# A 1x1 convolution over 392 columns in one piece, and weight parts written for 128 partitions by SyncE

## The chip, the cores and the metric

The kernel runs on the 8 cores of one Trainium2 chip, each with 4 of the 32 images. The time is the device time of the slowest core in microseconds (us); the median of the runs shown is 239.67 us.

## The reference

```
x = x + conv3x3(sign(gn(x)), sign(w)) * scale        # gn: GroupNorm, 32 groups
xn = gn(x)
r  = relu(bn(conv1x1(xn, w_reduce)))                 # 64 channels -> 16
ker = conv1x1(r, w_span)                             # 16 -> 7*7 taps for each of 16 groups, each pixel
out = x + sum over the 7x7 taps of xn(shifted) * ker # involution, 4 channels to a group
```

x has the shape (32, 64, 56, 56) in float32; the weights of the 1x1 convolutions are weight-normalised.

## The kernel before, in words

Each core works on two pairs of images (`PAIRS`, p = 0 and 1); a pair has 2 x 64 = 128 partitions (image and channel). In a first stage, for each pair: the mean over x, the signs (ScalarE), the 3x3 convolution on TensorE in 7 rows of 448 columns (`conv_row`, `paired_row`), its addition to x on VectorE (`add_conv`), the statistics, and the normalised image `xn`. Then the pair is turned around: `transposes(p, k)` does four quarters, k = 0 to 3, each of eight transposes of `xn` into a bank of PSUM. ScalarE's `high(p, k)` copies a quarter to `parts` as float16 (the high part), VectorE's `low(p, k)` subtracts that from the bank and stores the remainder (the low part). The two, and the high part once more as a third level, are written to DRAM (`parts_dram`, named D in the code): `parts_out` writes two levels from SyncE, `high_out` the third from ScalarE's queue. A partition of `parts` has 8 KB for each level, so that a quarter has 2 KB in a row.

From D the patches are loaded. A pair is worked off in E = 7 steps of 8 units (UNITS = 56), and step e needs `load_patches(e)`, two loads of 960 KB by SyncE. For the first three steps the rows come from the partitions 0 to 61 of `parts` alone. In the kernel before, the quarters of pair 0 are therefore written for the partitions below NEAR = 64 first (semaphore `d_near`), steps 0 to 2 wait for these alone, and the rest is written behind them (`d_written[0]`): the high parts by ScalarE after its four quarters, the low parts by SyncE after it has issued the loads of steps 0 to 2. For pair 1 everything is written for 128 partitions, two quarters at a time.

A unit (`taps` at L860 on TensorE) is 8 matmuls of 448 columns into a bank; VectorE multiplies the bank by the ReLU of the 1x1 convolution (`product`, L1184), GpSimd adds the halves (`folded`, L587), and TensorE adds up the folds of four units (`sums`, L906) and a bias (`bias`, L890) in two other banks. Each engine's stream is written out by hand. What stands between the units is set by tables of unit numbers: `T_AT` for the transposes of pair 1, `RED_AT` for its 1x1 convolution, `OUTPUTS_AT` for the outputs of earlier steps.

The 1x1 convolution (`reduce` at L845, with `relu` at L658) has 392 columns for each pair of images and each of eight positions. The kernel before does it in two pieces k of 196 columns; a piece is 32 matmuls (the trace counts 64, since one in float32 is two) from 64 partitions of `xn` into 32 partitions of a bank; the columns of `xn` are read with a stride of eight words, and in the inner step of 512 bytes. Then ScalarE does four ReLUs of 64 partitions, which release the bank.

Three banks of PSUM (`Ybank`) go round among convolution rows, transposes, reductions, units and outputs. `turns()` lists their users in the order of TensorE, user i has the bank i % 3, and TensorE waits before user i until user i - 3 has been read (`read_by`):

```
i = TURN[kind, p, k]
if i >= 3:
    pe.wait_ge(*read_by(*TURNS[i - 3]))
```

On VectorE, `product(p, 0)` waits for all ReLUs of the pair.

## Time and profile before

| | us |
|---|---|
| median of 3 runs | 239.67 (239.55 to 241.8) |
| the profiled execution, its own time | 240.01 |
| its span, first to last instruction, core 3 (slowest) | 238.2 |
| spans of the 8 cores | 233.4 to 238.2 |
| TensorE busy | 218.5 |
| VectorE busy | 179.2 |
| GpSimd busy | 139.5 |
| ScalarE busy | 62.9 |

The rows further below are of core 3, where no other is named. PE is TensorE's matmuls, DVE is VectorE, ACT ScalarE, POOL GpSimd, SPq and ACTq the DMA-issuing instructions of SyncE and ScalarE. In rows of a timeline stand: start in the span (us), duration (us), engine, line and operation, output<-input, shape, count; in brackets the idle time of the engine ahead of the first of them, and what ended it.

### The profile page before, as it was taken

Reading aid. Unit: us, or ns where it says so; the run is one execution under the profiler, and the core shown is the slowest. Engines: PE = TensorE matmul, PEld = TensorE weight load, DVE = VectorE, ACT = ScalarE, POOL = GpSimd, SP = SyncE. Lnnn points to the kernel's source line nnn. Section 1 sums busy time; section 2 is a strip of 40 time slices with the busy share of each in tenths; the row PEclk is TensorE's granted clock in tenths of the full one; section 3 lists DMA queues with packets and bytes.
Section 4 is the critical chain, followed back from the end, with each engine's and each line's share of the span. In section 5 each row is a group of like instructions: output and inputs, shape, how many; then the busy total and the mean of one; then the engine's idle time right before and its main releaser. Section 6 shows DMA issues by size and latency. Waiting matters only on the chain.

```text
span 238.2 us, 5327 instructions; the slowest of 8 cores (233.4 to 238.2 us)
## 1 busy us (share of the span) xinstructions
PE 218.5 (92%) x2219; PEld 104.0 (44%) x2219; DVE 179.2 (75%) x230; ACT 62.9 (26%) x72; POOL 139.5 (59%) x160
## 2 busy tenths in 40 slices
PE   7759999995898889999999999999999999999882
PEld 3324457751343334445534434444434444434441
DVE  2495889943489978886178788788887889987934
ACT  2252667264000852123330101101011510151050
POOL 5045024000366777773578989989989875697600
PEclk9967999999799999999999999999999999999995
DMA  5992083929994995999999988969859223163232
GB/s 104 269 302 60 15 189 75 243 80 302 324 332 172 228 329 191 276 301 303 309 304 240 307 250 209 334 155 306 220 213 330 80 77 80 58 254 77 41 154 117
DMA packets 14520, 48.88 MB, mean 205 GB/s; under 512 B 1726, under 2 KB 7279, under 8 KB 14319
## 3 DMA queue, kind: packets, MB, share of 16 engines
q1 hardware_dynamic: 8400, 40.48, 55.2%
q10 hardware_dynamic: 6096, 8.06, 13.1%
q8 instruction: 17, 0.28, 0.5%
q14 instruction: 7, 0.06, 0.1%
HBM read 34.87 MB, written 12.48 MB: 199 GB/s over the span
## 4 chain that ended last, share of the span: by engine, by line
POOL 41%; PE 19%; issue 14%; DMA 14%; DVE 5%; ACT 4%; SPq 1%; ACTq 1%; POOLq 0%; DVEq 0%
POOL folded L587 41%; PE ybank L776 6%; PE ybank L875 5%; DMA patches<-parts_dram 4%; DMA xs<-x_dram 3%; DMA parts_dram<-parts 3%; DVE prod L1184 2%; PE obank L890 2%; ACT parts L650 2%; DMA sums_dram<-osb 2%; DMA signs<-sums_dram 2%; PE obank L776 1%; ACT blocks L709 1%; PE obank L906 1%; PE ybank L955 1%
## 5 line engine op out<-in xcount | busy, mean ns | idle before, releaser
L587 POOL TENSOR_TENSOR folded<-prod 128x448 f32<-128x448 f32 x111 | 125.9, 1155 | 61.6 <-DVE prod L1184 61.6
L1184 DVE TENSOR_TENSOR prod<-ybank,relu 128x896 f32<-128x896 f32 x112 | 118.1, 1087 | 29.9 <-PE ybank L875 27.2
L875 PE MATMUL ybank<-patches,wspan 120*64 120x448 f16 x896 | 98.1, 358 | 6.8 <-DMA patches<-parts_dram 4.0
L875 PEld LDWEIGHTS ybank<-patches,wspan 120*64 120x64 f16 x896 | 45.4, 110 | 62.7 <-DVE prod L1184 21.5
L681 ACT ACTIVATE osb<-obank,alpha 128x448 f32<-128x448 f32 x13 | 8.3, 635 | 93.3 <-PE obank L906 93.3
L890 PE MATMUL obank<-patches,wbias 120*32 120x448 f16 x448 | 27.1, 363 | 0.0
L906 PE MATMUL obank<-folded,esum 128*32 128x448 f32 x222 | 26.8, 551 | 0.0
L776 PE MATMUL ybank<-signs,convw 128*128 128x448 bf16 x63 | 14.9, 405 | 2.2 <-ACT signs L621 2.2
L890 PEld LDWEIGHTS obank<-patches,wbias 120*32 120x32 f16 x448 | 9.5, 97 | 15.2 <-issue 10.8
L666 ACT ACTIVATE relu<-ybank,red_bias,red_scale 64x392 f32<-64x392 f32 x16 | 12.2, 761 | 13.9 <-PE ybank L856 13.5
L856 PE MATMUL ybank<-xn,wred 64*32 64x196 f32 x256 | 14.6, 588 | 0.6 <-ACT relu L666 0.6
L1198 DVE TENSOR_TENSOR xs<-ybank,xs 128x896 f32<-128x896 f32 (+3 forms) x7 | 12.0, 1720 | 2.4 <-PE ybank L955 2.4
L1171 DVE TENSOR_TENSOR parts<-ybank,parts 128x1024 f16<-128x1024 f32 x8 | 10.1, 1261 | 3.2 <-ACT parts L650 3.2
L709 ACT ACTIVATE blocks<-signs 112x2048 f32<-112x2048 f32 (+5 forms) x6 | 9.9, 1689 | 8.7 <-DMA signs<-sums_dram 7.9
L856 PEld LDWEIGHTS ybank<-xn,wred 64*32 64x32 f32 x256 | 10.1, 123 | 3.6 <-issue 1.6
L579 POOL TENSOR_SCALAR xn<-xs,small 128x448 f32<-128x448 f32 (+2 forms) x3 | 4.2, 1406 | 12.7 <-DVE small L1134 12.7
L914 PE MATMUL obank<-wbias 128*128 128x448 f16 x37 | 10.1, 447 | 1.3 <-POOL wbias L513 1.3
L1085 DVE TENSOR_REDUCE rowsums<-xs 128x14 f32<-128x784 f32 x8 | 7.8, 969 | 4.5 <-DMA xs<-x_dram 4.2
L776 PEld LDWEIGHTS ybank<-signs,convw 128*128 128x128 bf16 x63 | 6.7, 108 | 10.0 <-issue 5.4
L650 ACT ACTIVATE parts<-ybank 128x1024 f16<-128x1024 f32 x8 | 8.2, 1024 | 10.5 <-PE ybank L841 9.4
L621 ACT ACTIVATE signs<-xs,small 128x896 bf16<-128x896 f32 (+3 forms) x10 | 7.3, 809 | 12.0 <-DVE small L1093 12.0
L841 PE MATMUL ybank<-ident,xn 128*128 128x128 f32 x64 | 8.4, 278 | 1.1 <-ACT xn L639 1.0
(117 smaller groups left out, 129.8 us busy)
## 6 DMA issues: line engine op xcount, KB each, us to landing
patches<-parts_dram SPq DMA_DIRECT2D x28, 960.0 KB, 10.1
xs<-x_dram SPq DMA_DIRECT2D x8, 392.0 KB, 8.8
parts_dram<-parts SPq DMA_DIRECT2D x3, 1024.0 KB, 8.6
sums_dram<-osb ACTq DMA_DIRECT2D x13, 224.0 KB, 5.2
signs<-sums_dram ACTq DMA_DIRECT2D x13, 224.0 KB, 4.9
out_dram<-xs SPq DMA_DIRECT2D x2, 896.0 KB, 3.6
parts_dram<-parts ACTq DMA_DIRECT2D x3, 512.0 KB, 6.8
blocks<-signs SPq DMA_DIRECT2D x4, 290.0 KB, 4.7
```

The source lines that it names most:

```text
L587: pool.tensor_tensor(folded[:, u % 8, :], prod[:, u % 2, 0, :], prod[:, u % 2, 1, :], ALU.add).then_inc(fold_done, 1)
L650: act.activation(Ev[:, 0, k], bank("t", p, k)[:].rearrange("m y n -> m (y n)"), ACT.Copy).then_inc(high_done, 1)
L666: act.activation(to[:, :, JN // 2 * k:JN // 2 * (k + 1)], bank("red", p, k)[src, :, 0:JN // 2], ACT.Relu, bias=red_bias[src], scale=red_sc ...
L709: act.activation(to, rows, ACT.Copy).then_inc(arranged, 1)
L776: mm = pe.matmul(conv_bank(p, row)[:, 0:CW], convw[:, tap, :], sgn[:, p, CR * row + dh:CR * row + dh + CR, dw:dw + W], start=(tap == 0), s ...
L856: mm = pe.matmul(bank("red", p, k)[to:to + 32, b, 0:JN // 2], wred[C * b:C * (b + 1), h, px, :], rhs.rearrange("p y x -> p x y"), start=(p ...
L875: mm = pe.matmul(bank("unit", p, n)[64 * t:64 * t + 64, h, 0:N], wspan[0:ROWS, stack, 2 * gp + t, h, :], of_group(e, stack, 2 * gp + t), s ...
L890: pe.matmul(Obank[e % 2][32 * t:32 * t + 32, 0:N], wbias[0:ROWS, stack, 4 * t + i, :], of_group(e, stack, 4 * t + i), start=(stack == 0 an ...
L906: mm = pe.matmul(Obank[e % 2][32 * (gp // 2):32 * (gp // 2) + 32, 0:N], esum[:, 16 - 16 * (gp % 2):48 - 16 * (gp % 2)], term, start=False, ...
L914: pe.matmul(at[:, 0:448], wbias[:, 0, 0:4, :].rearrange("k a n -> k (a n)"), wbias[:, 0, 0:14, :].rearrange("k a n -> k (a n)"), start=Tru ...
L1184: dve.tensor_tensor(prod[:, u % 2].rearrange("m h (n c) -> m h n c", c=GC), bank("unit", p, n)[:, :, 0:N].rearrange("m h (n c) -> m h n c" ...
L1198: dve.tensor_tensor(rows, bank("out", group, k)[:, :, 0:PY * blocks * width].rearrange("p i (r x) -> p i r x", x=width), rows, ALU.add).th ...
```

## The change

The quarters of pair 0 are written for all 128 partitions, high part and low parts, by SyncE, and every load of pair 0 waits for all of it (`d_written[0]`); ScalarE issues no write for pair 0. VectorE does `low(0, 0)` ahead of `add_conv(1, 0, 1)`, and `add_conv(1, 1, 2)` behind all low parts. TensorE does the four quarters of transposes of pair 0 in a row. The 1x1 convolution is one piece of 392 columns: `reduce(0, 0)` ahead of `paired_row(4)`, that of pair 1 behind unit 34 instead of two pieces behind units 29 and 31, and the ReLU works on 392 columns of both images at once, four instructions instead of eight.

```diff
-NEAR, NEAR_STEPS = 64, 3
-NEAR_WRITE, DWRITE = 16 * 2 * TURNED, (16 * 2, 16 * 4)
+DWRITE = (16 * 2 * TURNED, 16 * 4)
...
-RED_AT = {29: 0, 31: 1}
+RED_AT = {34: 0}
...
-    order += [("t", 0, k) for k in range(4)] + [("sel", 0, 2), ("sel", 0, 3), ("bsel", 0, 0), ("red", 0, 0), ("red", 0, 1)]
+    order += [("t", 0, k) for k in range(4)] + [("sel", 0, 2), ("sel", 0, 3), ("bsel", 0, 0), ("red", 0, 0)]
...
-                    "red": (r_done, 8 * p + 4 * (k + 1)),
+                    "red": (r_done, 4 * (p + 1)),
...
-            def parts_out(p, k, many, done, first=0, last=128):
+            def parts_out(p, k, many, done):
...
-                sp.dma_start(D[p, first:last, 0:2, at], parts[first:last, :, at]).then_inc(done, 16)
+                sp.dma_start(D[p, :, 0:2, at], parts[:, :, at]).then_inc(done, 16)
+
+            def high_out(p, k, many, done):
+
+                sp.wait_ge(high_done, 4 * p + k + many)
+                at = slice(1024 * k, 1024 * (k + many))
+                sp.dma_start(D[p, :, 2, at], parts[:, 0, at]).then_inc(done, 16)
...
-                if e < NEAR_STEPS:
-                    sp.wait_ge(d_near, NEAR_WRITE)
-                else:
-                    sp.wait_ge(d_written[e // E], DWRITE[e // E])
+                sp.wait_ge(d_written[e // E], DWRITE[e // E])
...
             for k in range(4):
-                parts_out(0, k, 1, d_near, 0, NEAR)
+                high_out(0, k, 1, d_written[0])
+                parts_out(0, k, 1, d_written[0])
...
-                    if e == 0:
-                        parts_out(0, 0, 4, d_written[0], NEAR)
...
-                        act.activation(to[:, :, JN // 2 * k:JN // 2 * (k + 1)], bank("red", p, k)[src, :, 0:JN // 2],
+                        act.activation(to, bank("red", p, k)[src, :, 0:JN],
...
-                high_out(0, k, 1, d_near, 0, NEAR)
-            high_out(0, 0, 4, d_written[0], NEAR)
             weights(2)
-            for b in range(2):
-                relu(0, b)
+            relu(0, 0)
...
-                                rhs = xn4[C * b:C * (b + 1), cy:cy + JY, left:left + W // 2 - PX + 1:PX, yp]
-                                mm = pe.matmul(bank("red", p, k)[to:to + 32, b, 0:JN // 2], wred[C * b:C * (b + 1), h, px, :],
+                                rhs = xn4[C * b:C * (b + 1), cy:cy + JY, left:left + W - PX + 1:PX, yp]
+                                mm = pe.matmul(bank("red", p, k)[to:to + 32, b, 0:JN], wred[C * b:C * (b + 1), h, px, :],
...
-            for k in range(3):
+            for k in range(4):
                 transposes(0, k)
-            paired_row(2, range(0, 4))
-            transposes(0, 3)
-            paired_row(2, range(4, 5))
+            paired_row(2, range(0, 5))
...
             reduce(0, 0)
             paired_row(4)
-            reduce(0, 1)
...
+            low(0, 0)
             add_conv(1, 0, 1)
+            for k in range(1, 4):
+                low(0, k)
             add_conv(1, 1, 2)
-            for k in range(4):
-                low(0, k)
```

SyncE's queue around the writes of pair 0 (`parts_dram`) and the loads of the patches, before and after:

```order
12 DMA parts_dram<-parts 64x2x1024 x4
13 DMA patches<-parts_dram 128x1x3840 x6
14 DMA parts_dram<-parts 64x8192
15 DMA patches<-parts_dram 128x1x3840 x4
16 DMA parts_dram<-parts 128x2x2048
17 DMA patches<-parts_dram 128x1x3840 x2
```

```order
16 L426 DMA parts_dram<-parts 128x1024
17 L420 DMA parts_dram<-parts 128x2x1024
18 L426 DMA parts_dram<-parts 128x1024
19 L420 DMA parts_dram<-parts 128x2x1024
20 L444 DMA patches<-parts_dram 128x1x3840 x10
21 L420 DMA parts_dram<-parts 128x2x2048
```

The rows 12 to 15 of the changed queue are two more pairs like 16 and 17. Four writes of 64 partitions became eight of 128, and the write between the loads of steps 2 and 3 is gone.

VectorE's stream between the normalised image (L1140, after L1132) and the weights (`wspan`); L1171, after L1163, is `low`, and L1104, after L1096, is `add_conv`:

```order
50 L1140 TENSOR_SCALAR xn<-xs,small 128x8x56 x2
51 L1104 SCALAR_TENSOR_TENSOR xs<-obank,scale,xs 128x448 x2
52 L1171 TENSOR_TENSOR parts<-ybank,parts 128x1024 x4
53 L1104 SCALAR_TENSOR_TENSOR xs<-obank,scale,xs 128x448
54 L1067 CAST wspan<-ybank 128x2x64x8
```

```order
50 L1132 TENSOR_SCALAR xn<-xs,small 128x8x56 x2
51 L1163 TENSOR_TENSOR parts<-ybank,parts 128x1024
52 L1096 SCALAR_TENSOR_TENSOR xs<-obank,scale,xs 128x448
53 L1163 TENSOR_TENSOR parts<-ybank,parts 128x1024 x3
54 L1096 SCALAR_TENSOR_TENSOR xs<-obank,scale,xs 128x448 x2
55 L1059 CAST wspan<-ybank 128x2x64x8
```

One low part moved ahead of both convolution rows, and the second row moved behind all low parts.

TensorE's stream from the bias behind unit 29 on (units are L875, after L870, eight matmuls each; the bias L890, after L885; the sums L906, after L901; the reduction L856, after L851):

```order
120 L890 MATMUL obank<-patches,wbias 32x448 x16
121 L856 MATMUL ybank<-xn,wred 32x196 x32
122 L875 MATMUL ybank<-patches,wspan 64x448 x16
123 L906 MATMUL obank<-folded,esum 32x448 x4
124 L856 MATMUL ybank<-xn,wred 32x196 x32
125 L875 MATMUL ybank<-patches,wspan 64x448 x16
126 L890 MATMUL obank<-patches,wbias 32x448 x16
127 L875 MATMUL ybank<-patches,wspan 64x448 x16
```

```order
117 L885 MATMUL obank<-patches,wbias 32x448 x16
118 L870 MATMUL ybank<-patches,wspan 64x448 x16
119 L901 MATMUL obank<-folded,esum 32x448 x4
120 L870 MATMUL ybank<-patches,wspan 64x448 x16
121 L885 MATMUL obank<-patches,wbias 32x448 x16
122 L870 MATMUL ybank<-patches,wspan 64x448 x8
123 L851 MATMUL ybank<-xn,wred 32x392 x32
124 L870 MATMUL ybank<-patches,wspan 64x448 x8
125 L901 MATMUL obank<-folded,esum 32x448 x4
126 L870 MATMUL ybank<-patches,wspan 64x448 x16
127 L885 MATMUL obank<-patches,wbias 32x448 x16
```

Two pieces, behind units 29 and 31, became one behind unit 34, with as many matmuls as one piece had and twice the columns.

## Rows read from the trace of the kernel before

**Rows 1.** The chain that ended last, in order of time: start, us, what.
```profile
43.50 6.50 DMA parts_dram<-parts
50.01 0.56 SPq L443
```

**Rows 2.** Timeline of all engines, 36 to 44 us.
```profile
36.48 1.02 ACT L650 ACTIVATE parts<-ybank 128x1024 f16<-128x1024 f32 x1
36.75 1.26 DVE L1104 SCALAR_TENSOR_TENSOR xs<-obank,scale,xs 128x448 f32<-128x448 f32 x2
37.53 0.49 ACTq L656 DMA_DIRECT2D parts_dram<-parts  x1
37.94 2.42 DVE L1171 TENSOR_TENSOR parts<-ybank,parts 128x1024 f16<-128x1024 f32 x2
...
39.17 4.90 SPq L422 DMA_DIRECT2D parts_dram<-parts  x4
```

**Rows 3.** Windows: us, busy PE, PEld, DVE, ACT, POOL, PEclk, DMA share, GB/s.
```profile
41.00:44.00 3.00, 3.00 (x24) 1.59 (x23) 2.67 (x4) 1.38 (x2) 0.00 (x0) 1.00 0.98 214
44.00:47.00 3.00, 3.00 (x74) 2.44 (x76) 2.84 (x12) 0.67 (x1) 0.00 (x0) 1.00 1.03 261
47.00:50.00 3.00, 3.00 (x46) 1.48 (x30) 2.13 (x4) 1.05 (x2) 0.00 (x0) 1.00 0.46 130
```

**Rows 4.** DMA queues at 41:43, 108:110, 219:220 us: packets, MB, share of 16 engines.
```profile
q1 hardware_dynamic: 225, 0.43, 97.5%
...
q10 hardware_dynamic: 316, 0.59, 87.6%
...
q10 hardware_dynamic: 133, 0.22, 56.8%
```

**Rows 5.** Timeline of PE, the first units of pair 0.
```profile
60.66 2.30 PE L875 MATMUL ybank<-patches,wspan 120*64 120x448 f16 x16 [4.02 <-DMA patches<-parts_dram]
...
64.50 3.46 PE L875 MATMUL ybank<-patches,wspan 120*64 120x448 f16 x32
```

**Rows 6.** The same two rows on core 2.
```profile
57.45 1.70 PE L875 MATMUL ybank<-patches,wspan 120*64 120x448 f16 x16 [1.95 <-DMA patches<-parts_dram]
...
59.95 3.22 PE L875 MATMUL ybank<-patches,wspan 120*64 120x448 f16 x32
```

**Rows 7.** Window behind TensorE's restart, core 3, columns as in rows 3.
```profile
61.50:65.00 3.50, 3.50 (x30) 1.26 (x28) 2.72 (x3) 0.00 (x0) 1.96 (x2) 0.52 1.05 320
```

**Rows 8.** Timeline of PE around the two reductions of pair 1.
```profile
107.30 3.43 PE L856 MATMUL ybank<-xn,wred 64*32 64x196 f32 x64
110.66 1.70 PE L875 MATMUL ybank<-patches,wspan 120*64 120x448 f16 x16
...
113.82 3.79 PE L856 MATMUL ybank<-xn,wred 64*32 64x196 f32 x64 [0.57 <-ACT relu L666]
117.55 1.70 PE L875 MATMUL ybank<-patches,wspan 120*64 120x448 f16 x16
...
120.61 1.70 PE L875 MATMUL ybank<-patches,wspan 120*64 120x448 f16 x16 [0.49 <-ACT relu L666]
...
125.64 0.57 PE L875 MATMUL ybank<-patches,wspan 120*64 120x448 f16 x4
```

**Rows 9.** Timeline of ACT, the ReLUs behind the first reduction.
```profile
110.85 2.92 ACT L666 ACTIVATE relu<-ybank,red_bias,red_scale 64x392 f32<-64x392 f32 x4 [4.17 <-PE ybank L856]
```

**Rows 10.** Timeline of DVE around the two reductions.
```profile
108.18 1.12 DVE L1184 TENSOR_TENSOR prod<-ybank,relu 128x896 f32<-128x896 f32 x1
...
118.53 2.09 DVE L1184 TENSOR_TENSOR prod<-ybank,relu 128x896 f32<-128x896 f32 x2 [4.80 <-PE ybank L875]
```

**Rows 11.** The page's costliest groups: line, operation, count, busy, mean ns, idle before.
```profile
L906 PE MATMUL obank<-folded,esum 128*32 128x448 f32 x222 | 26.8, 551 | 0.0
...
L856 PE MATMUL ybank<-xn,wred 64*32 64x196 f32 x256 | 14.6, 588 | 0.6 <-ACT relu L666 0.6
```

**Rows 12.** Timeline of ACT, the root of pair 0.
```profile
32.89 0.20 ACT L627 ACTIVATE small<-small 128x1 f32<-128x1 f32 x1
```

More of the change, by code:

```diff
@@ L249, in build @@
         low_done = sem("low_done")
-        d_near = sem("d_near")
         d_written = [sem(f"d_written{p}") for p in range(PAIRS)]
@@ L647, in high, with high_out @@
                 if p > 0:
-                    act.wait_ge(d_near, NEAR_WRITE)
                     act.wait_ge(d_written[p - 1], DWRITE[p - 1])
                 act.activation(Ev[:, 0, k], bank("t", p, k)[:].rearrange("m y n -> m (y n)"), ACT.Copy).then_inc(high_done, 1)
-            def high_out(p, k, many, done, first=0, last=128):
+            def high_out(p, k, many, done):
                 act.wait_ge(high_done, 4 * p + k + many)
                 at = slice(1024 * k, 1024 * (k + many))
-                act.dma_start(D[p, first:last, 2, at], parts[first:last, 0, at]).then_inc(done, 16)
+                act.dma_start(D[p, :, 2, at], parts[:, 0, at]).then_inc(done, 16)
             def relu(p, k):
-                act.wait_ge(r_ready, 2 * p + k + 1)
+                act.wait_ge(r_ready, p + 1)
                 for t in range(2):
@@ L851, in reduce @@
                         for dy in range(PY):
-                            to, left = 64 * h + 32 * dy, PAD + px + W // 2 * k
+                            to, left = 64 * h + 32 * dy, PAD + px
                             cy, yp = (dy + PAD) // 2, (dy + PAD) % 2
                             for b in range(2):
-                                rhs = xn4[C * b:C * (b + 1), cy:cy + JY, left:left + W // 2 - PX + 1:PX, yp]
-                                mm = pe.matmul(bank("red", p, k)[to:to + 32, b, 0:JN // 2], wred[C * b:C * (b + 1), h, px, :],
+                                rhs = xn4[C * b:C * (b + 1), cy:cy + JY, left:left + W - PX + 1:PX, yp]
+                                mm = pe.matmul(bank("red", p, k)[to:to + 32, b, 0:JN], wred[C * b:C * (b + 1), h, px, :],
                                                rhs.rearrange("p y x -> p x y"), start=(px == 0), stop=(px == PX - 1))
@@ L1179, in product @@
                 if n == 0:
-                    dve.wait_ge(r_done, 8 * (p + 1))
+                    dve.wait_ge(r_done, 4 * (p + 1))
                 if u >= 2:
```

## The prediction

> **What bounds the kernel now.** I read the chain that ended last first. In the middle of the span it is GpSimd's folds, fed by VectorE and TensorE at the same pace, and the change leaves that loop alone. Ahead of it stands one long serial piece: the last low part is ready at 43.5, its write into DRAM has landed at 50.01, and only then SyncE issues the first patch load [rows 1]. TensorE had run out of work 4.02 us before that load landed, at 60.66 [rows 5]. So whatever moves the landing at 50.01 moves everything behind it, one for one. In the timeline of the first transposes I then read who feeds the writes: ScalarE makes a high part in 1.02 us and issues its write itself in 0.49, VectorE starts the first low part only behind two convolution rows, at 37.94, and SyncE issues the low writes from 39.17 [rows 2]. The windows show that the DMA engines are full from 41 to 47 and half empty from 47 to 50 [rows 3]: the writes wait for bandwidth, not for SyncE. The second place is the 1x1 convolution of the second pair, which stands between the units: GpSimd, VectorE and TensorE have no slack there, and VectorE starves behind it [rows 8, 10].
>
> **The writes of pair 0.** Before, four quarters of 64 partitions (1.57 MB in all) must land before load 0; the other 64 partitions' high parts (0.52 MB, ScalarE's queue) run among them, and their low parts follow later. After, all 128 partitions must land: 3.15 MB, all on SyncE's queue, in 1,536 packets of 2 KB. Twice the bytes, so the price of a byte decides. I take it from the DMA queues' rows, as share times 16 engines times the window over the MB: writes from partitions 0 to 63 alone cost 0.975 x 32 / 0.43 = 72.6 engine-us per MB; writes from 128 partitions under load from all cores cost 0.876 x 32 / 0.59 = 47.5; and 128 partitions with nothing beside them 0.568 x 16 / 0.22 = 41.3 [rows 4]. The packets are of nearly the same size in the three (2 KB, about 1.9 KB, 1.8 KB), so it is the number of partitions that differs, not the packet. I take 47.5, since all cores write here at once.
> The Trainium skill has a rule for this (SBUF — State Buffer, Door 1: The DMA port swizzle): partitions 0 to 63 reach only 8 of the 16 ports through which DMA enters. By its figures (16 ports of 32 bytes at 850 MHz) eight give an estimate of 218 GB/s, and the trace agrees with 214 GB/s at a share of 0.98 [rows 3].
>
> Now the times. In the after kernel ScalarE issues nothing, so its high parts follow each other as transposes come: 36.48, 37.55, 38.6 and, with the fourth transpose waiting for the first low part's bank, 39.95. VectorE does the first low part ahead of the convolution rows: 37.55 to 38.8, one row to 39.45, then three low parts of 1.2 to 43.05; before, the last ended at 43.5. SyncE issues a high and a low write per quarter at about 0.6 each, eight in all, the last at about 43.1 to 43.75. The first high quarter (0.26 MB) goes out alone in the gap; the other 2.88 MB flow from 38.85 plus some 1.35 us (before: issue 39.17, SyncE's queue filling at about 40.5), so from 40.2. At 47.5 they take 2.88 x 47.5 / 16 = 8.6, to 48.8. The same sum for before: 1.44 MB at 72.6 and 0.52 MB at 47.5 are 8.1 us, from 40.2 to 48.3, and the landing came at 50.01, a tail of 1.7. So after: 48.8 + 1.7 = 50.5, **+0.4 us** rounded down. Bounds: at 41.3 per MB 49.3 (-0.7); at 72.6 per MB 40.2 + 13.1 + 1.7 = 55.0 (+5.0).
>
> What else moves there. TensorE does all four transposes ahead of the third paired row; that row's successor waits for a convolution row which VectorE now adds behind all low parts (43.75, where TensorE arrives at about 43.3). All of it ends around 56.9 instead of 56.6, and the ReLUs at about 57.7, both under the wait that ends at 60.66 [rows 5]: no cost. That cover is at least 3 us. The far low write, 1.05 MB behind load 2, disappears, so load 3 no longer waits for it; unit 24 needs load 3 long after, so nothing is gained. The clock: TensorE restarts after 4.02 us of idling, and its granted clock is 0.52 from 61.5 to 65 [rows 7]; the first two units and the bias take 3.84 us to the next unit [rows 5], on core 2, idle for 1.95, 2.50 [rows 6]. The idle time stays about 4 us: same cost.
>
> **The 1x1 convolution of pair 1.** Before: two reductions of 64 matmuls over 196 columns, 3.36 and 3.73 us, and two waits of TensorE for the ReLU (0.57 and 0.49) [rows 8], since three banks go round and the second reduction takes the bank of the first. After: one of 64 over 392, behind unit 34, and one round of four ReLUs. How long is it? A 196-column matmul lasts 588 ns here, more than a 448-column float32 matmul that reads its columns in a row (551) [rows 11]. The reduction reads every eighth word, 512 bytes apart in the inner step, so the reading of columns sets its pace and twice the columns take twice the time: 6.8 us. From the other side, if starts and weight loads set it (64 each, as before), it stays 3.5; upper end 7.3. I take 6.8, for the 588.
> The Trainium skill (SBUF — State Buffer, Specifications) says that each step to a new 16-byte line costs a penalty, and every column is a new line here; with contiguous columns' pace the sum would be the lower end, so the rule and the 588 ns lie on one side.
> The ReLU: 0.73 us for 392 elements and 0.20 for one [rows 9, 12] give 1.33 ns per element, so 784 take 1.24, four 4.96 (bounds 3.8 to 5.8).
>
> TensorE from 107.30, by the rows' durations (two units 1.70, sums 0.9, bias 0.87) [rows 8]: units 30 and 31 to 108.9, sums to 109.8, unit 32 to 110.65, 33 to 111.5, bias to 112.35; unit 34 waits for no more than product 31 (product 29 starts at 108.18 [rows 10], then some 1.2 each) and ends at 113.2. Reduction to 120.0. Units 35 and 36 with sums between have the other two banks: to 122.6. Unit 37 needs the reduction's bank: ReLUs from 120.1 to 125.05, a new wait of 2.4 us, unit 37 to 125.9, bias to 126.8, and unit 38 starts there. Before, it started at 125.64 [rows 8]. So **+1.15 us**: 0.3 less in the matmuls, 1.4 more in waiting. Bounds: 3.5 and 3.8 give -3.3; 7.3 and 5.8 give +2.5. Behind the waiting unit 37 stand the bias and all later units; ScalarE's gather waits behind the ReLUs, but its bank is wanted only at unit 41.
>
> **Sum.** The profiled execution took 240.01, of which 238.2 are the span: 240.01 + 0.4 + 1.15 = 241.6. It stands 0.34 above the median of the runs, 239.67, so the forecast is 239.67 + 1.55 = 241.2.
>
> **Rivals.**
> - The forecast: 241.2 (239.9 to 242.6). Chance 0.50.
> - Packets, not partitions: a 2-KB packet costs 72.6 per MB from wherever it comes. For it: the only 2-KB packets of this trace do cost that. Against: 1.8-KB packets at 41.3 [rows 4]. The load starts 5.0 later: 239.67 + 5.0 + 1.15 = 245.8, slower. It decides from about 53 per MB on, where the writes alone cost over 1.4 us. Chance 0.12.
> - DRAM is shared: single-queue writes of all eight cores reach only 60 per MB. 40.2 + 10.8 + 1.7 = 52.7, +2.7: 243.5. Nothing in the rows shows such a rate for 128 partitions. Chance 0.10.
> - The reduction is bound by starts and weight loads: 3.5 us. Unit 38 then starts at 113.2 + 3.5 + 0.1 + 4.96 + 0.85 + 0.87 = 123.5, -2.15: 239.67 + 0.4 - 2.15 = 237.9. For it: 64 starts in 3.4 us. Against: the 588 ns. Chance 0.17.
> - The writes land at 49.3 and TensorE's idle time falls near 3 us, where core 2 kept its full clock after 1.95: -0.7 - 1.35 + 1.15 = -0.9: 238.8. Against: TensorE ends no later than about 57, so some 3 us remain. Chance 0.11.
>
> **How the numbers follow.** A measurement of this kernel tells about 1% from no change, so faster is below 237.3 and slower above 242.1. Faster: the part of the fourth case that falls lower, 0.05. Slower: the second and third cases whole (0.22) and the upper tail of the first (0.11), 0.33. Within: 0.62. The range leaves out the lower half of the fourth case (0.08) and most of the second (0.10): 238.0 to 244.6.
>
> **What would show it.** In the profile of the changed kernel: the queue's price for the writes between 41 and 48, near 47.5 engine-us per MB and well above 214 GB/s; SyncE's first patch load at 50.4; the reduction of pair 1 at 6.8 us (matmuls of about 1,000 ns); the ReLUs at 1.24; and a wait of TensorE for the ReLU of 2.4 us three units behind the reduction, with the two old ones gone. Wrong would be: a first load at 53 or later (second and third case), a reduction under 5 us (fourth), a granted clock of 1.0 from 60 to 65 (fifth).

## The result, and the profile after

The changed kernel took 242.14 us (median of 20 runs), the kernel before 240.35 on the same chip (20 runs). The ratio is 1.0072, with a 95% interval of 1.0057 to 1.0088: slower for certain, by some 1.7 us, and by less than the 1% of the prediction's classes. The profiled execution took 242.61 us; its slowest core is again core 3, with a span of 240.8.

First the writes. The chain that ended last in the kernel after, around the landing of the last low part:

```profile
41.48 0.96 SPq L420
42.48 0.69 SPq L426
43.22 6.91 DMA parts_dram<-parts
50.15 0.60 SPq L444
50.79 10.19 DMA patches<-parts_dram
61.12 2.82 PE ybank L870 x16
```

The DMA queue of SyncE from 41 to 43 us and from 41 to 48 us (packets, MB, share of 16 engines):

```profile
q1 hardware_dynamic: 367, 0.70, 104.5%
...
q1 hardware_dynamic: 1088, 2.05, 104.4%
```

The windows of the kernel after, columns as in [rows 3]:

```profile
41.00:44.00 3.00, 2.77 (x23) 1.48 (x20) 3.00 (x5) 1.02 (x1) 0.00 (x0) 1.00 1.06 336
44.00:47.00 3.00, 3.00 (x56) 1.81 (x63) 2.22 (x10) 0.00 (x0) 0.00 (x0) 1.00 1.10 270
47.00:50.00 3.00, 3.00 (x38) 2.25 (x30) 2.69 (x5) 0.00 (x0) 0.00 (x0) 1.00 0.58 173
61.00:65.00 4.00, 3.88 (x32) 1.86 (x32) 2.12 (x3) 0.00 (x0) 1.13 (x1) 0.57 1.01 311
125.00:126.00 1.00, 0.87 (x8) 0.37 (x8) 0.00 (x0) 0.71 (x2) 0.66 (x1) 1.00 1.27 305
126.00:127.00 1.00, 1.00 (x18) 0.38 (x16) 0.88 (x1) 0.00 (x0) 0.00 (x0) 0.70 0.50 201
127.00:128.00 1.00, 1.00 (x8) 0.36 (x6) 0.21 (x1) 0.00 (x0) 0.71 (x1) 0.50 1.07 399
...
130.00:131.00 1.00, 1.00 (x12) 0.16 (x8) 0.86 (x2) 0.00 (x0) 0.80 (x1) 1.00 0.96 366
```

Where the writes moved 214 GB/s at a share of 0.98 [rows 3], they now move 336 from 41 to 44: in the first two of these microseconds 1.045 x 32 / 0.70 = 47.8 engine-us per MB, against 72.6 before [rows 4]. Then the price rises. From 44 to 47 the kernel after moves 270 GB/s and the kernel before 261 [rows 3], and over the whole stretch from 41 to 48 the new writes cost 1.044 x 112 / 2.05 = 57.0. No run here tells what raises it. Twice the bytes still land at nearly the old time. The first patch load goes out at 50.15 instead of 50.01 [rows 1], and as a mean over the eight cores at 49.57 instead of 49.32. The last four rows belong to the second place; the 0.50 in their clock column was not foreseen.

Second the 1x1 convolution of pair 1. Timeline of TensorE in the kernel after, for [rows 8]:

```profile
107.79 1.70 PE L870 MATMUL ybank<-patches,wspan 120*64 120x448 f16 x16
...
113.70 6.96 PE L851 MATMUL ybank<-xn,wred 64*32 64x392 f32 x64
120.59 0.95 PE L870 MATMUL ybank<-patches,wspan 120*64 120x448 f16 x8
121.47 0.96 PE L901 MATMUL obank<-folded,esum 128*32 128x448 f32 x8
122.35 0.95 PE L870 MATMUL ybank<-patches,wspan 120*64 120x448 f16 x8
125.13 0.95 PE L870 MATMUL ybank<-patches,wspan 120*64 120x448 f16 x8 [1.83 <-ACT relu L664]
126.01 1.34 PE L885 MATMUL obank<-patches,wbias 120*32 120x448 f16 x16
127.28 2.93 PE L870 MATMUL ybank<-patches,wspan 120*64 120x448 f16 x16
```

Timeline of ScalarE, the four ReLUs, for [rows 9]:

```profile
120.76 4.32 ACT L664 ACTIVATE relu<-ybank,red_bias,red_scale 64x784 f32<-64x784 f32 x4 [13.59 <-PE ybank L851]
```

The page of the kernel after, for [rows 11]:

```profile
L851 PE MATMUL ybank<-xn,wred 64*32 64x392 f32 x128 | 14.0, 972 | 0.0
```

Read them downwards. The reduction is one block of some 6.9 us (6.96 by its row, 6.89 to the start of the next). Three pieces of other work follow, and then unit 37 waits 1.83 us for the ReLUs. Unit 37 itself still runs at full speed. Behind it the bias takes 1.34 us instead of 0.94, and the units 38 and 39 take 2.93 instead of 1.70: the granted clock has gone to its lower level (0.50, that is 1.2 GHz) for about three microseconds. Unit 38 starts at 127.28, 1.64 later than before [rows 8]. Of this 0.49 was there ahead of the reduction already (units 30 and 31 start at 107.79; before, the reduction stood ahead of them, from 107.30 to 110.66, so the same point without it was 107.30), and 1.15 came in it, in the wait and the bias. The slow units 38 and 39 add 1.23 behind that. The chain later shows the sum: the product that stands in it at 200.08 before stands there at 202.93 after, 2.85 later, and behind it the two chains are nearly equally long (37.9 us after, 38.1 before). These are the slowest cores of two profiled executions, whose spans differ by 2.6 us; over all runs the change costs some 1.7. Of the eight cores, five (0, 1, 3, 4, 7) have this second stretch at the low clock, all of the four slowest among them. In the kernel before no core has it.

### The profile page after: what moved, and what is told of

It is laid out like the page before. It is cut to its first block, busy times and chain, and to the rows that moved or that the text cites. A ratio compares the mean times of both kernels' runs of the same rounds, so it can differ in the third digit from the quotient of the medians.

```text
span 240.8 us, 5061 instructions; the slowest of 8 cores (234.1 to 240.8 us)
## 1 busy us (share of the span) xinstructions
PE 219.7 (91%) x2091; PEld 101.8 (42%) x2091; DVE 179.7 (75%) x230; ACT 59.0 (24%) x64; POOL 139.0 (58%) x160
## 4 chain that ended last, share of the span: by engine, by line
POOL 40%; PE 19%; issue 15%; DMA 14%; DVE 6%; ACT 2%; SPq 2%; POOLq 0%; DVEq 0%; ACTq 0%
POOL folded L586 40%; PE ybank L771 6%; PE ybank L870 5%; DMA patches<-parts_dram 4%; DMA xs<-x_dram 4%; DMA parts_dram<-parts 3%; DVE prod L1176 2%; PE obank L885 2%; DMA signs<-sums_dram 2%; DMA sums_dram<-osb 2%; PE obank L771 1%; DVE parts L1163 1%; ACT blocks L707 1%; PE obank L901 1%; PE ybank L950 1%
## 5 line engine op out<-in xcount | busy, mean ns | idle before, releaser
L1176 DVE TENSOR_TENSOR prod<-ybank,relu 128x896 f32<-128x896 f32 x112 | 119.4, 1097 | 31.8 <-PE ybank L870 27.9
L870 PE MATMUL ybank<-patches,wspan 120*64 120x448 f16 x896 | 100.0, 362 | 8.5 <-DMA patches<-parts_dram 4.4
L870 PEld LDWEIGHTS ybank<-patches,wspan 120*64 120x64 f16 x896 | 45.8, 111 | 66.8 <-DVE prod L1176 20.4
L885 PE MATMUL obank<-patches,wbias 120*32 120x448 f16 x448 | 27.2, 365 | 0.0
L901 PE MATMUL obank<-folded,esum 128*32 128x448 f32 x222 | 26.8, 551 | 0.0
L885 PEld LDWEIGHTS obank<-patches,wbias 120*32 120x32 f16 x448 | 9.5, 97 | 15.3 <-issue 10.8
L664 ACT ACTIVATE relu<-ybank,red_bias,red_scale 64x784 f32<-64x784 f32 x8 | 8.4, 1056 | 23.6 <-PE ybank L851 23.4
L851 PE MATMUL ybank<-xn,wred 64*32 64x392 f32 x128 | 14.0, 972 | 0.0
L1163 DVE TENSOR_TENSOR parts<-ybank,parts 128x1024 f16<-128x1024 f32 x8 | 9.6, 1221 | 3.2 <-ACT parts L648 3.2
L851 PEld LDWEIGHTS ybank<-xn,wred 64*32 64x32 f32 x128 | 7.7, 124 | 3.7 <-issue 2.2
```

Source lines behind the costliest of these rows:

```text
L664: act.activation(to, bank("red", p, k)[src, :, 0:JN], ACT.Relu, bias=red_bias[src], scale=red_scale[src]).then_inc(r_done, 1)
L851: mm = pe.matmul(bank("red", p, k)[to:to + 32, b, 0:JN], wred[C * b:C * (b + 1), h, px, :], rhs.rearrange("p y x -> p x y"), start=(px == ...
L870: mm = pe.matmul(bank("unit", p, n)[64 * t:64 * t + 64, h, 0:N], wspan[0:ROWS, stack, 2 * gp + t, h, :], of_group(e, stack, 2 * gp + t), s ...
L885: pe.matmul(Obank[e % 2][32 * t:32 * t + 32, 0:N], wbias[0:ROWS, stack, 4 * t + i, :], of_group(e, stack, 4 * t + i), start=(stack == 0 an ...
L901: mm = pe.matmul(Obank[e % 2][32 * (gp // 2):32 * (gp // 2) + 32, 0:N], esum[:, 16 - 16 * (gp % 2):48 - 16 * (gp % 2)], term, start=False, ...
L1163: dve.tensor_tensor(at(1), bank("t", p, k)[:].rearrange("m y n -> m (y n)"), at(0), ALU.subtract).then_inc(low_done, 1)
```

## The experiments

Ratios are against the kernel before, timed on the same chip, with 95% intervals. "Kernel after" and "before" are this case's two.

### The two halves of the change, one at a time

**e1_one_piece**: the kernel before with the new convolution alone, for both pairs; the writes of pair 0 stay near and far.

```diff
-RED_AT = {29: 0, 31: 1}
+RED_AT = {34: 0}
...
-                                rhs = xn4[C * b:C * (b + 1), cy:cy + JY, left:left + W // 2 - PX + 1:PX, yp]
+                                rhs = xn4[C * b:C * (b + 1), cy:cy + JY, left:left + W - PX + 1:PX, yp]
```

> The kernel before, with the 1x1 convolution alone changed: one piece of 392 columns behind unit 34. Theory (the loss is the reduction's, with the wait for the ReLU and the low clock that the changed kernel's profile shows behind it): the reduction of pair 1 takes 6.9 us, the wait behind it 1.8, the granted clock falls to 0.5 about 2 us after the wait, and the time is 0.6% to 0.9% above the kernel before, as of the whole change (0.72%). Rival (the loss is the writes' and the one piece is free): within 0.2% of the kernel before. First load of patches issued at 49 to 50, as before.

**e2_full_writes**: the kernel after with the convolution in two pieces again (the same diff with its signs turned). It keeps the new writes and with them the new order of the low parts and of the transposes.

> The changed kernel with the 1x1 convolution back in two pieces of 196 columns behind units 29 and 31; the writes for 128 partitions by SyncE and the order of the low parts are kept. Theory: the first load is issued within 0.5 us of where it was before (50.0 on the slowest core), no low clock behind the reductions, and the time is within 0.2% of the kernel before. Rival (the writes carry the loss): 0.5% or more above it.

e1 took 242.27 us, ratio 1.0046 (1.0021 to 1.0071). e2 took 241.42, ratio 1.0024 (0.9996 to 1.0052). Together 1.0070, the whole change has 1.0072: the halves add up. By the medians the convolution is the larger part, though the two intervals overlap; it is clear of noise, and the writes alone can't be told from nothing. In e2 the first load goes out at 49.55 (mean of the cores; before 49.32). In e1 four cores (0, 2, 5, 7) show the low clock behind the wait, the slowest two, 5 and 2, among them; in e2 none does. Timeline of TensorE of e1, core 5:

```profile
113.73 7.11 PE L855 MATMUL ybank<-xn,wred 64*32 64x392 f32 x64
...
125.28 0.95 PE L874 MATMUL ybank<-patches,wspan 120*64 120x448 f16 x8 [1.80 <-ACT relu L666]
126.16 1.48 PE L889 MATMUL obank<-patches,wbias 120*32 120x448 f16 x16
127.57 2.80 PE L874 MATMUL ybank<-patches,wspan 120*64 120x448 f16 x16
```

The same picture without the new writes, and none of it in e2: the low clock comes with the convolution.

### Is it the partitions that set a byte's price?

Both kernels are the kernel after with each of the eight writes of pair 0 cut into two of 64 partitions, the same bytes in the same 2 KB packets. The loads wait for all sixteen.

**e3_near_then_far**: partitions 0 to 63 of all quarters, then 64 to 127.

```diff
-            for k in range(4):
-                high_out(0, k, 1, d_written[0])
-                parts_out(0, k, 1, d_written[0])
+            for half in (slice(0, 64), slice(64, 128)):
+                for k in range(4):
+                    high_out(0, k, 1, d_written[0], half)
+                    parts_out(0, k, 1, d_written[0], half)
```

> The changed kernel, each write of pair 0 cut into two of 64 partitions: first partitions 0 to 63 of all quarters, then 64 to 127. Same bytes, same packets of 2 KB, 16 writes instead of 8. Theory (ports: half of the partitions reach half of the ports): 72 engine-us per MB instead of 48 throughout, the writes flow for some 13.5 us from 40, and the first load is issued at 54.5 to 56, 4.5 to 6 us later than in the changed kernel; time 1.8% to 2.5% above the kernel before... that is 245 to 247 us. Rival (a price per packet, or a cost of the queue, whatever the partitions): unchanged, 50 and 242. Rival (SyncE's 16 issues bind): price under 60 with gaps in the DMA share.

**e4_even_then_odd**: the same with `(slice(0, 128, 2), slice(1, 128, 2))`.

> The changed kernel, each write of pair 0 cut into two of 64 partitions: first the even partitions of all quarters, then the odd ones. Same sizes and counts as with near then far; only which partitions. Theory (ports): even partitions reach all ports, so about 48 engine-us per MB as with 128 partitions, first load issued at 50 to 51, 242 us. Rival (64 partitions are slow, whichever they are): as near then far, 55 and 246.

e3 took 246.85 us, ratio 1.0242 (1.0197 to 1.0287); e4 243.89, ratio 1.0118 (1.0080 to 1.0157). SyncE's queue of e3, core 1, from 41 to 43 us:

```profile
q1 hardware_dynamic: 244, 0.43, 96.1%
```

and of e4, core 5, from 43 to 45:

```profile
q1 hardware_dynamic: 373, 0.67, 90.1%
```

That is 71.5 against 43.0 engine-us per MB for packets of one size: 64 neighbouring partitions are dear, 64 spread over all 128 are as cheap as all. On all eight cores of e4 the price of these two microseconds is 43 to 46, while they together move some 2,470 GB/s; the kernel after moves some 2,260 in the same two, at 58 to 65. So it is not the sum of what the cores move that raises the price in the kernel after. The first load of e3 goes out at 53.4 to 54.8, as a mean 4.8 later than after; the prediction's rival of the packets, with such a price, had 5.0 and 2.6% for the whole change, and e3 has 2.4%. The trace of e4 also shows what its time is made of: the sixteen issues of some 0.6 us follow each other closely in SyncE's queue,

```profile
44.20 0.61 SPq L420 DMA_DIRECT2D parts_dram<-parts  x1
...
49.81 0.61 SPq L420 DMA_DIRECT2D parts_dram<-parts  x1
```

the last at 49.81, and the first load goes out at 52.0 to 53.0 behind them. Both kernels have the convolution in one piece, with a reduction of 6.5 to 6.9 us and a wait of 1.75 to 1.87 behind it, and only one of their eight cores each (core 7) has the low clock there. Timeline of TensorE of e4, core 5 (its slowest):

```profile
116.56 6.66 PE L852 MATMUL ybank<-xn,wred 64*32 64x392 f32 x64
...
127.72 0.95 PE L871 MATMUL ybank<-patches,wspan 120*64 120x448 f16 x8 [1.85 <-ACT relu L665]
128.59 0.94 PE L886 MATMUL obank<-patches,wbias 120*32 120x448 f16 x16
```

I had expected 242 for e4; the price came out near the expected 48, the time did not, because sixteen issues take longer than the bytes.

### What the wait and the clock behind the convolution cost

**e5_half_relu**: the kernel after, in which the ReLUs of pair 1 work on 196 of the 392 columns. The other half of pair 1's ReLU output is left out (it is zero). The reduction and all else stay.

```diff
+                many = JN if p == 0 else JN // 2
...
-                        act.activation(to, bank("red", p, k)[src, :, 0:JN],
+                        act.activation(to[:, :, 0:many], bank("red", p, k)[src, :, 0:many],
```

> The changed kernel, but the four ReLUs of pair 1 work on the first 196 of the 392 columns only; the others of pair 1 are left at zero (part of the output is therefore not the reference's). The matmuls of the reduction are as in the changed kernel. Theory (the low clock of TensorE behind the reduction comes with its wait for the ReLU): ReLUs of 0.72 us, the wait behind unit 36 falls from 1.83 to 0.4 or less, no granted clock under 0.9 between 112 and 138 us on any core, and the time is 239.5 to 240.8, 0.5% to 1% below the changed kernel. Rival (the long reduction itself brings the low clock, with or without the wait): the low clock stays on most cores, and only 1.4 us are saved there. Rival (the low clock costs nothing in the end, since the other engines bind): the time falls by less than the wait.

It took 239.69 us, ratio 0.9990 (0.9966 to 1.0014): 0.8% below the kernel after. Timeline of TensorE of e5, core 2:

```profile
113.11 6.77 PE L855 MATMUL ybank<-xn,wred 64*32 64x392 f32 x64
...
122.94 0.95 PE L874 MATMUL ybank<-patches,wspan 120*64 120x448 f16 x8 [0.42 <-ACT relu L668]
123.81 0.94 PE L889 MATMUL obank<-patches,wbias 120*32 120x448 f16 x16
124.69 1.70 PE L874 MATMUL ybank<-patches,wspan 120*64 120x448 f16 x16
```

The reduction is as long as ever, the wait is 0.35 to 0.42, and the granted clock stays at 1.00 on all eight cores. One long reduction in place of two short ones costs nothing measurable by itself; the wait and the clock behind it are the loss. Both went at once, so e5 does not say which share each has.

**e6_columns_in_a_row**: the kernel after, with the 1x1 convolution reading contiguous columns, not those of the image (so it is left out in all but its work).

```diff
-                                rhs = xn4[C * b:C * (b + 1), cy:cy + JY, left:left + W - PX + 1:PX, yp]
+                                rhs = xn[C * b:C * (b + 1), 256 * cy:256 * cy + JN].rearrange("p (y x) -> p y x", x=JN // JY)
...
-                                               rhs.rearrange("p y x -> p x y"), start=(px == 0), stop=(px == PX - 1))
+                                               rhs, start=(px == 0), stop=(px == PX - 1))
```

> The changed kernel with the reduction reading 392 columns that lie in a row in place of every eighth word (wrong columns, so the ReLU and the output are not the reference's); counts, widths, weights and banks are the same. Theory (reading spread columns sets the pace): the reduction of pair 1 falls from 6.9 us to 3 to 4, and a matmul from 972 ns to 500 to 600. Rival (starts, weight loads or the writing of columns set it): unchanged, above 6 us.

**e7_half_by_half**: the kernel after, with the loop over the two halves of the output outermost; the first half's two ReLUs start in the middle of the reduction.

```diff
-                for px in range(PX):
-                    for h in range(HALVES):
+                for h in range(HALVES):
+                    for px in range(PX):
```

> The changed kernel with the reduction's loops turned, so that the 32 matmuls of the first output half (partitions 0 to 63 of the bank) come first and its two ReLUs run while TensorE does the second half. Same matmuls, same columns. If the pace is set by reading columns in each half of the rows (two groups of input partitions read at once), the reduction stays at 7 us, the wait behind unit 36 is gone, with it the low clock, and the time is 0.5% to 1% below the changed kernel (240 to 241). Rival (eight matmuls must run side by side, over four groups of output partitions, to hide the reading): the reduction takes 10 to 14 us and the time rises by 1% to 3%.

e6 took 236.5 us (one run). Timeline of TensorE of e6, core 0:

```profile
114.02 2.86 PE L851 MATMUL ybank<-xn,wred 64*32 64x392 f32 x64
...
121.35 0.95 PE L870 MATMUL ybank<-patches,wspan 120*64 120x448 f16 x8 [1.82 <-ACT relu L664]
122.23 0.94 PE L885 MATMUL obank<-patches,wbias 120*32 120x448 f16 x16
```

The same 64 matmuls of 392 columns take 2.86 us instead of 6.96. So neither starts nor weight loads set the pace, but the reading of spread columns, as the prediction had it from 588 ns. The wait of 1.82 stays on all cores, and one of eight (core 7) has the low clock behind it, where five of eight had it in the kernel after.

e7 took 241.98 us, ratio 1.0059 (1.0025 to 1.0093). Timeline of TensorE of e7, core 4:

```profile
111.11 10.46 PE L851 MATMUL ybank<-xn,wred 64*32 64x392 f32 x64
121.50 0.95 PE L870 MATMUL ybank<-patches,wspan 120*64 120x448 f16 x8
...
123.26 1.71 PE L870 MATMUL ybank<-patches,wspan 120*64 120x448 f16 x16
```

The wait is gone and the clock stays at 1.00 on all cores, behind 10.46 us of reduction. But the reduction is 3.5 us longer, though one of its matmuls is recorded with 941 ns on average, no more than the 972 of the kernel after: 64 of them overlap less. What differs is that matmuls that follow each other now go to two groups of 32 output columns instead of four. The length is the one that the rival had, and the kernel is no faster than after. (Ahead of the first unit the longer reduction of pair 0 leaves TensorE only 0 to 1.7 us idle, and the clock stays up there too.) Its profiled execution took 240.05, 1.9 below its median, so its other executions lose time in a place that no trace shows.

Taken together, cores with the low clock behind the reduction, one profiled execution each:

| reduction | wait | cores |
|---|---|---|
| 6.5 to 7.1 us | 1.8 | 5 of 8 (after), 4 of 8 (e1), 1 of 8 (e3), 1 of 8 (e4) |
| 2.9 to 3.0 us | 1.8 | 1 of 8 (e6), 1 of 8 (e12, below) |
| 6.5 to 6.9, and 9.7 to 10.5 us | 0.4, none | 0 of 8 (e5), 0 of 8 (e7) |
| two short ones | 0.5 to 0.9 | 0 of 8 in each of before, e2, e8, e9, e10, e11 |

In these traces the wait is needed: without it no core of 64 has the low clock. It is not enough: with it 13 of 48 have it. That the long reduction is needed too is not shown, since e3 and e4 have it and fare no worse than e6 and e12; what else decides stays open.

### Putting it to use

**e8_near_32**: e2 (new writes, two pieces), with partitions 0 to 31 of each quarter written first and step 0 waiting for these alone; the other 96 partitions are written between and behind them.

```diff
+                if e == 0:
+                    sp.wait_ge(d_near, NEAR_WRITE)
+                else:
+                    sp.wait_ge(d_written[e // E], DWRITE[e // E])
...
+                high_out(0, k, 1, d_near, 0, NEAR)
+                parts_out(0, k, 1, d_near, 0, NEAR)
```

> A version meant to beat both: two pieces of the reduction as in the kernel before, and the writes of pair 0 ordered by need. Step 0's patches come from the partitions 0 to 29, so that load 0 waits for the partitions 0 to 31 of every quarter alone; the other 96 partitions of quarters 0 and 1 and the high parts of 2 and 3 are written in the gaps, the low parts of 2 and 3 behind load 0. All by SyncE. Theory (load 0 waits for bytes in the queue): 2.3 MB instead of 3.15 stand ahead of it and little behind the last low part, so it is issued at 47 to 48.5 instead of 50, lands before TensorE has been idle for 2 us, the clock stays at 1.0 there on most cores, and the time is 237 to 239, 0.5% to 1.5% below the kernel before. Rival (load 1, which must wait for the rest, then comes late for unit 8): a wait of TensorE for patches near 70 us and no gain.

It took 244.01 us, ratio 1.0154 (1.0124 to 1.0185), and my theory fell: the first load goes out at 48.7 to 50.5, no earlier than before, with the DMA engines full and moving 193 GB/s from 41 to 44, where the kernel after moves 336. In that stretch writes of 32 partitions stand among writes of 96, so the 193 is of both; the near writes at least gain nothing over the 214 of 64 partitions [rows 3]. And load 1, behind the rest, comes late. Timeline of TensorE of e8, core 3:

```profile
72.90 3.20 PE L881 MATMUL ybank<-patches,wspan 120*64 120x448 f16 x16 [3.65 <-DMA patches<-parts_dram]
```

**e9_rows_inside**: the kernel before, with `xn` stored so that the 28 row pairs of a column stand in a row, which is what the inner step of the reduction reads. The transposes read their columns with a stride of 32 words in return, and the normalisation writes in the new order.

```diff
-        xn4 = xn[:].rearrange("p (cy x y) -> p cy x y", x=XW, y=2)
+        xn4 = xn[:].rearrange("p (x y cy) -> p cy x y", x=XW, y=2)
...
-                                          xn[:, COLS * cy:COLS * cy + COLS], ident[:])
+                                          xn[:].rearrange("p (m cy) -> p cy m", cy=CY)[:, cy], ident[:])
```

> The kernel before with the normalised image stored so that the 28 row pairs of one column lie in a row (one line of the layout, the order inside the normalising instructions, and the transposes read their 128 columns with a stride of 32 words). The reduction then really reads runs of 28 words. Theory from the run with columns in a row (6.9 down to 2.8 us for 392 columns): each piece of 196 falls from 3.4 to 3.7 us to about 1.5 to 2; two of them stand between the units of pair 1, where TensorE has no slack, so up to 4 us are saved there, and the ReLU (2.9 us a piece) takes over as a wait of about 1 to 2 us in all. Price to be found: the weight loads of the transposes read spread columns now; four quarters stand between the units. If a quarter stays at 1.0 us the time is 236.5 to 238.5 (1% below before); if spread weight loads cost as much as spread columns did, a quarter takes 2 to 2.5 us and the time is within 0.5% of before.

It took 236.1 us against 240.11, ratio 0.9819 (0.9783 to 0.9855). Timeline of TensorE of e9, core 0:

```profile
107.59 1.59 PE L858 MATMUL ybank<-xn,wred 64*32 64x196 f32 x64 [0.57 <-ACT relu L668]
```

and groups of e9 by line and form:

```profile
L843 PEld LDWEIGHTS ybank<-ident,xn 128*128 128x128 f32 x64 | 7.7, 194 | 1.7 <-issue 1.3 <-DVE prod L1186 0.4
L640 ACT ACTIVATE xn<-xs,small 128x1568 f32<-128x1568 f32 x2 | 3.6, 1848 | 0.4 <-ACT osb L683 0.4
```

A reduction takes 1.59 instead of 3.43 [rows 8], twice in pair 1: some 3.7 us, near to the 4.0 gained. The weight loads of the transposes become 194 ns (before 141), and ScalarE's normalisation 1,848 ns instead of 3,384. The reductions of pair 0 get shorter too, so that TensorE idles 5.4 to 8.2 us ahead of the first unit, and every core restarts at the low clock (first two units 3.06 to 3.20).

**e10_kept_warm**: the kernel before, with eight matmuls that nobody reads behind the last convolution row.

```diff
+            pe.wait_ge(conv_added, PAIRS * CHUNKS - 1)
+            keep_warm(8, Obank[1])
```

> The kernel before with 8 matmuls of 448 columns (1.5 us) put behind the last convolution row of pair 1, into a bank that nobody reads, so that TensorE idles 1.5 us less ahead of the first unit. Theory (the slowest cores are those on which the clock falls in that wait, which costs them 1.4 us): the first 16 matmuls of the units take 1.7 us on most cores instead of 2.3 to 3.2, and the time is 0.3% to 0.6% below the kernel before (238.5 to 239.3). Rival (the clock falls anyway, or other cores become the slowest at the same time): within 0.2%.

**e11_rows_inside_warm**: e9 and 24 such matmuls.

> The kernel with rows inside, with 24 matmuls (4.5 us at full clock) behind the last convolution row of pair 1. With the short reductions TensorE idled 5.4 to 8.1 us ahead of the first unit and every core ran its first units at the low clock (3.2 us instead of 1.7 for 16 matmuls). Theory: idle time of 1 to 3.6 us, full clock on most cores, 1 to 1.5 us less: 234.6 to 235.3, 2.2% below the kernel before. Rival: the load lands before the fillers end on the early cores and nothing is gained on the slowest: 236.

**e12_after_rows_inside_warm**: the kernel after with the same two edits.

> The changed kernel (one piece of 392 columns, writes for 128 partitions by SyncE) with the same two edits: rows inside, and 24 matmuls behind the last convolution row. The reduction of pair 1 should take 2.9 to 3.1 us, its wait for the ReLU stays at 1.8, and, as where columns lay in a row, no low clock behind it on most cores. Theory: the change costs 0.3 to 0.8 us more than the two pieces (waits 1.8 against 1.05, matmuls 3.0 against 3.6), so 235 to 236, within 0.3% of the other kernel of this call. Rival (writes or order of the low parts cost as well): 1 us or more above it.

e10 took 239.12 us, ratio 0.9954 (0.9931 to 0.9976): four cores now start their first units at the full clock (1.70), the four whose load lands last still idle up to 3.0 us and take 1.92 to 3.12. e11 took 235.2, ratio 0.9769 (0.9734 to 0.9804), the fastest kernel here and faster than both of this case. e12 took 238.33, ratio 0.9900 (0.9854 to 0.9945). Timeline of TensorE of e11, core 6 (its slowest):

```profile
61.09 2.98 PE L877 MATMUL ybank<-patches,wspan 120*64 120x448 f16 x16 [4.11 <-DMA patches<-parts_dram]
```

and of e12, core 6 (its slowest):

```profile
61.39 3.20 PE L872 MATMUL ybank<-patches,wspan 120*64 120x448 f16 x16 [4.87 <-DMA patches<-parts_dram]
...
114.35 2.98 PE L853 MATMUL ybank<-xn,wred 64*32 64x392 f32 x64
...
121.81 1.68 PE L872 MATMUL ybank<-patches,wspan 120*64 120x448 f16 x8 [1.83 <-ACT relu L666]
123.42 1.68 PE L887 MATMUL obank<-patches,wbias 120*32 120x448 f16 x16
125.03 1.81 PE L872 MATMUL ybank<-patches,wspan 120*64 120x448 f16 x16
```

e12 stands 3.1 us above e11, where 0.3 to 0.8 was expected and 1 or more was the rival's. A part is seen in the rows: the wait of 1.83 stays, since the ReLUs set it and not the reduction, and the low clock comes behind it once more, on this one core, which ends last. Unit 38 starts there at 125.03, in e11 at 121.32: 1.46 of these 3.71 stand ahead of the reductions, and 1.47 are unit 37 and the bias at the low clock. The rest is not settled: on four cores (0, 2, 4, 6) TensorE waited 4.6 to 5.1 us for load 0, though it was issued only 0.3 later there than in e11, as a mean. Whether the loads that follow right behind it in the new queue slow it down, or chance did in one profiled execution, none of these runs tells. Core 7 of e12 shows one more thing: the clock fell behind a wait of 1.94, right behind 24 dense matmuls.

```profile
50.88 4.71 PE L911 MATMUL obank<-wbias 128*128 128x448 f16 x24
57.53 2.17 PE L872 MATMUL ybank<-patches,wspan 120*64 120x448 f16 x16 [1.94 <-DMA patches<-parts_dram]
59.64 1.68 PE L887 MATMUL obank<-patches,wbias 120*32 120x448 f16 x16
```

## Why the prediction was right, and where it was wrong

It gave 241.2 us, a range of 238.0 to 244.6, and most of the chance to "within 1%". 242.14 lies in the range and +0.72% in the class. The kernel before was 0.68 slower in these runs than in those shown, so the change itself is the better measure: forecast +1.55, measured some +1.7. Step by step:

- **The writes, +0.4.** The first load went out at 50.15 (forecast 50.4 to 50.5, before 50.01), and e2 leaves 1.0024 (0.9996 to 1.0052) for this half. The step from partitions to price, the heart of this term, is shown by e3 and e4: 71.5 from 64 neighbours, 43.0 from 64 that are spread, with equal packets. By the rule named in the prediction (the Trainium skill, SBUF — State Buffer, Door 1: The DMA port swizzle) the partitions 0 to 63 reach 8 of the 16 ports and every second partition of 128 reaches all 16, and the two prices agree with it. Both rivals on the writes, by packets and by shared DRAM, fall: 350 GB/s on core 3 from 41 to 43, while all cores write, is more than a price of 60 or 72.6 would let through (267 and 220), and e4 has 43 to 46 on all cores.
- **The price of 47.5 itself.** This term was mis-sized. It was 47.8 from 41 to 43, but 57.0 from 41 to 48, the stretch that the prediction had named for it, and above the 53 where it let the packets decide. The row behind the 47.5 is not of writes alone, as the prediction read it: from 108 to 110 ScalarE's queue in the kernel before also had a load under way, `signs<-sums_dram`, issued at 99.49 and landed 10.7 later. That the landing still came early is luck: by 41 us the queue had moved 0.82 MB (0.26 from 36 to 39, 0.56 from 39 to 41), where the sum has 0.53, and the earlier start made up for the dearer bytes.
- **TensorE's idle time ahead of the first unit, no cost.** 4.40 against 4.02, the clock 0.57 behind it (61 to 65) against 0.52 (61.5 to 65), the first two units and the bias to the next unit 4.13 against 3.84. On core 3 the first unit starts 0.46 later (0.14 from the issue, the rest from the landing) and 0.29 is lost behind it; 0.49 of this is left at unit 30. Near enough to nothing, but not nothing.
- **The length of the reduction, 6.8.** 6.9, by matmuls of 972 ns (forecast about 1,000). e6 shows the reason to be the right one: columns in a row take 2.86. The rival of starts and weight loads is gone. A penalty for each new 16-byte line, as the prediction had it (the Trainium skill, SBUF — State Buffer, Specifications), agrees with the two durations. A part of the duration that the 588 ns could not show is how far the eight accumulations overlap: with the loops turned (e7) the same matmuls take 10.46.
- **The ReLUs and the wait, 1.24 and 2.4.** Too large: 4.32 for four, 1.08 each, and the wait was 1.83. This term was mis-sized. I had put a line through 0.73 us for 392 elements and 0.20 for one; the second point was too far from the work for a slope.
- **+1.15 up to unit 38.** The number came out, 1.15, from parts that were not those of the forecast: a wait 0.6 shorter, a reduction and units that together take some 0.2 longer, and 0.4 of a bias at the low clock. An agreement of this kind proves nothing.
- **The clock behind the wait.** This is the step that failed. The prediction looked at the granted clock only ahead of the first unit and let everything behind the new wait run at the old durations ("unit 37 to 125.9, bias to 126.8, and unit 38 starts there"). On five of eight cores the clock went down there, for 0.40 in the bias and 1.23 in the units 38 and 39. [Rows 7] had shown what a wait can do to the clock, and the wait that the change adds was the forecast's own; it should have been asked there too, with a bound of a unit or two at half speed. That the sum still lay close comes of a smaller wait on the one side and this on the other, and is luck.
- **Which cost decides.** e5 takes the wait down to 0.4 and with it the low clock, and the kernel stands where before stands (0.9990, 0.9966 to 1.0014), with the new writes in it. The loss of the change is the wait at unit 37 and what follows from it; how it divides between the idle time and the clock was not measured.

## What to carry to other kernels

Price the bytes of a DMA by the partitions that they come from: the same megabyte took 72 engine-us from 64 neighbouring partitions, 43 from 64 spread ones and 48 to 57 from all 128, so a "write only what is needed first" may save nothing. A new wait of TensorE can cost twice, once as idle time and once as units at half clock; look for it wherever a change merges two short pieces into a long one with one release. And when a matmul's duration is above that of one with contiguous columns, change the layout of what it reads before its place in the order: that gave 1.8% here, where merging the pieces lost 0.5% (e1).

## What the runs showed of the hardware that was not expected

- The granted clock fell to 0.5 behind a wait of only 1.8 us, but not on every core: on 11 of 32 with a reduction of some 7 us ahead of it (after, e1, e3, e4), on 2 of 16 with one of 3 (e6, e12), and on none of 64 where it was under 1 us or there was none. At the start of the units too, the same length of wait did either: the clock stayed up behind 1.95 [rows 6] and fell behind 1.94 (e12, core 7).
- Making work ahead of a wait shorter slowed down the work behind it: with the shorter reductions of pair 0 (e6, e9) TensorE idled 5.4 to 8.6 us, and all cores restarted at the low clock (3.06 to 3.20 for two units in e9, 1.70 at full clock). With twenty-four matmuls that nobody reads, four of eight cores restarted at the full clock (e11); the gain in time, 0.9819 to 0.9769, is within the two intervals.
- Sixty-four matmuls that read spread columns take 6.9 us when eight groups alternate and 9.7 to 10.5 when four do, though a single one is recorded with 972 ns in the first case and 941 in the second.
- Reading weights with a stride of 32 words costs little (194 ns against 141 for 128 columns of float32), and ScalarE's normalisation of the same 1,568 elements took 1,848 ns instead of 3,384 when the inner step of its source fell from 56 words to 2 and that of its destination from 2 to 1; the runs don't tell which of the two counts.
- 128 partitions at once did not hold their price: on core 3 of the kernel after a megabyte cost 47.8 engine-us from 41 to 43 us and 57.0 over 41 to 48, with the DMA engines full.
